# Subtractions of the low parts of the layer score rows moved from GpSimd to VectorE

### What is the reference?

```python
# attention block: 12 heads of 32
q, k, v = x @ Wq + bq, x @ Wk + bk, x @ Wv + bv
scores = where(adj > 0, q @ k.T / sqrt(32) + beta * adj, -9e15)
x = layernorm(x + softmax(scores) @ v)
h = x
for l in range(2):
    m_left, m_right = h @ W_left[l].T, h @ W_right[l].T
    u_left, u_right = h @ m_left.T / sqrt(384), h @ m_right.T / sqrt(384)
    u = u_left * adj_tri + u_left * diag_mask + u_right * adj_tri.T
    e = exp(u) * adj                         # the score rows of a layer
    attention = e / (sum(e, axis=2) + 1e-10)
    ctx = attention @ (h @ W_lin[l].T + b_lin[l])
    h = relu(norm(ctx) * ln_a[l] + ln_b[l])  # (ctx - mean) / (std + 1e-3)
x = layernorm(x + h)
```

### What was edited?

The sixteen `row_lo` subtractions (four in each slot) leave GpSimd's program and enter VectorE's, each at a fixed place among masking, weighing and splitting. Operands and semaphores stay the same.

```diff
@@ vector @@
+        def row_lo(k, t):
+            dve.wait_ge(e_hi, k * NT + t + 1)
+            nc.vector.tensor_tensor(slot_e(k)[:, 1, t, :], e_row[t % 3][:, :], slot_e(k)[:, 0, t, :].bitcast(F32),
+                                    ALU.subtract).then_inc(e_lo, 1)
+
@@ slots 0 to 2 @@
             feature_lo(k + 1, 1)
             mask_row(k, 2)
             feature_lo(k + 1, 2)
+            row_lo(k, 0)
             weigh_row(k, 2)
             mask_row(k, 3)
+            row_lo(k, 1)
             side_lo(k + 1, DC)
             weigh_row(k, 3)
-            for r in range(DC + 1, 3 * DC):
+            row_lo(k, 2)
+            side_lo(k + 1, DC + 1)
+            row_lo(k, 3)
+            for r in range(DC + 2, 3 * DC):
                 side_lo(k + 1, r)
@@ slot 3 @@
         weigh_row(k, 1)
         mask_row(k, 2)
+        row_lo(k, 0)
         weigh_row(k, 2)
         mask_row(k, 3)
+        row_lo(k, 1)
+        weigh_row(k, 3)
+        row_lo(k, 2)
         value_lo(k, 0)
-        weigh_row(k, 3)
+        row_lo(k, 3)
         for n in range(1, NT):
             value_lo(k, n)
@@ gpsimd @@
-        def row_lo(k, t):
-            pool.wait_ge(e_hi, k * NT + t + 1)
-            nc.gpsimd.tensor_tensor(slot_e(k)[:, 1, t, :], e_row[t % 3][:, :], slot_e(k)[:, 0, t, :].bitcast(F32),
-                                    ALU.subtract).then_inc(e_lo, 1)
             if k == 1:
                 layer_weight_lo(5)
-            for t in range(NT):
-                row_lo(k, t)
             if k == 0:
                 diagonals(1)
```

### Where does the old version spend its time?

How to read it: one execution, slowest core, us unless ns; L and a number is a source line. 1 busy time by engine, 2 the same in 40 slices (tenths; PEclk the granted TensorE clock), 3 DMA queues, 4 the chain that set the end, 5 groups by cost and what they waited for, 6 DMA issues and landing times.

```text
span 335.4 us, 5649 instructions; the slowest of 8 cores (333.2 to 335.4 us)
## 1 busy us (share of the span) xinstructions
PE 300.9 (90%) x1940; PEld 252.0 (75%) x1940; DVE 243.6 (73%) x575; ACT 188.7 (56%) x392; POOL 126.8 (38%) x132
## 2 busy tenths in 40 slices
PE   1769999999999888999999999999899999999940
PEld 0558867887778546678689879998699987989840
DVE  2699677978978787777639953588555784599696
ACT  3578987979878867787641543137311363033531
POOL 2027447960001810053041368634251051554555
PEclk9979999999999959999999999999999999999995
DMA  6664775694433277000029200200000000000022
GB/s 141 188 136 117 160 186 130 162 285 110 105 78 86 54 151 246 0 4 1 2 83 189 98 2 0 70 2 1 0 2 0 2 1 0 2 0 1 2 94 94
DMA packets 18140, 25.02 MB, mean 75 GB/s; under 512 B 3392, under 2 KB 11072, under 8 KB 18112
## 3 DMA queue, kind: packets, MB, share of 16 engines
q1 hardware_dynamic: 18112, 24.66, 28.9%
HBM read 14.95 MB, written 1.57 MB: 49 GB/s over the span
## 4 chain that ended last, share of the span: by engine, by line
PE 61%; DVE 17%; ACT 7%; issue 6%; DMA 4%; POOL 2%; SPq 2%; POOLq 0%; DVEq 0%; ACTq 0%
PE bank L475 12%; PE bank L627 11%; PE bank L696 7%; PE bank L491 7%; PE bank L442 6%; PE bank L652 6%; PE bank L468 5%; PE bank L678 4%; PE bank L449 3%; DVE e_row L1110 3%; DMA x_raw<-in_xT 2%; ACT e_row L834 2%; DMA y<-in_Wv 2%; DVE sm L1004 2%; SPq L388 1%
## 5 line engine op out<-in xcount | busy, mean ns | idle before, releaser
L789 ACT ACTIVATE sm<-sm,least 128x512 f32<-128x512 f32 x96 | 69.5, 724 | 13.6 <-DVE least L1004 12.6
L1004 DVE CUSTOM_DVE_ANT_0 sm<-bank,bias 128x512 f32<-128x512 f32 x96 | 65.2, 684 | 11.2 <-PE bank L468 10.3
L475 PE MATMUL bank<-ident,sm 128*128 128x128 f32 x384 | 59.3, 278 | 4.3 <-DVE pT L1013 4.0
L475 PEld LDWEIGHTS bank<-ident,sm 128*128 128x128 f32 x384 | 46.3, 142 | 20.6 <-issue 8.5
L468 PE MATMUL bank<-k_stack,q_stack 96*128 96x512 f32 x96 | 42.4, 442 | 4.8 <-DMA q_stack<-q_hi_part 4.8
L1013 DVE COPY pT<-bank 128x512 f32<-128x512 f32 x48 | 33.0, 687 | 13.8 <-PE bank L475 13.8
L442 PE MATMUL bank<-xs,weights 128*128 128x512 f32 x108 | 35.5, 449 | 7.4 <-ACT xs L766 7.4
L797 ACT COPY pT<-bank 128x512 f32<-128x512 f32 x48 | 27.7, 578 | 14.0 <-PE bank L475 13.7
L627 PE MATMUL bank<-xs,weights 128*128 128x512 f32 x108 | 29.9, 409 | 1.9 <-DVE m_left L1081 1.4
L1406 POOL TENSOR_TENSOR e_part<-e_row,e_part 128x512 fp32r<-128x512 f32 x12 | 17.0, 1417 | 37.6 <-ACT e_part L839 37.6
L1370 POOL TENSOR_TENSOR weights<-x_raw,weights 128x1152 fp32r<-128x1152 f32 x3 | 8.0, 2682 | 58.3 <-ACT weights L807 58.3
(11 more groups left out here) (143 smaller groups left out, 587.6 us busy)
## 6 DMA issues: line engine op xcount, KB each, us to landing
q_stack<-q_hi_part SPq DMA_DIRECT2D x48, 64.0 KB, 2.0
k_stack<-k_hi_part SPq DMA_DIRECT2D x40, 64.0 KB, 2.1
aT<-in_adjT SPq DMA_DIRECT2D x2, 1024.0 KB, 7.7
x_raw<-in_xT SPq DMA_DIRECT2D x6, 256.0 KB, 4.8
y<-in_x SPq DMA_DIRECT2D x2, 768.0 KB, 8.4
q_stack<-q_lo_part SPq DMA_DIRECT2D x20, 64.0 KB, 2.4
bias<-in_adj SPq DMA_DIRECT2D x2, 512.0 KB, 7.8
bias<-in_adj SPq DMA_DIRECT2D x1, 1024.0 KB, 10.0
```

The lines of the kernel that those rows point to most:

```text
L475: last = nc.tensor.transpose(ps_t[T % 2][:, m * P:(m + 1) * P], sm[:, T % RING, m * P:(m + 1) * P], ident[:, :])
L789: nc.scalar.activation(tile, tile, ACT.Exp, bias=least[:, T % RING:T % RING + 1], scale=-1.0, accum_out=sums[G % 2][:, n, j:j + 1]).then_i ...
L1004: nc.vector.tensor_tensor_reduce(out=sm[:, T % RING, :], in0=ps_s[T % 3][:, :], in1=bias[u][:, t // HG, :], scale=1.0, scalar=BIG, op0=ALU ...
```

### What were the times without the change?

| | before |
|---|---|
| median of the timed runs | 337.16 us (336.66 lowest) |
| time of the profiled execution | 337.15 us |
| span of its slowest core (others 333.2 to 334.9) | 335.4 us |
| granted TensorE clock, mean of dies 0 and 1 | 0.970 and 0.978 |
| busy: PE, DVE, ACT, POOL | 300.9, 243.6, 188.7, 126.8 us |
| chain that ended last | PE 61%, DVE 17%, ACT 7%, issue 6%, DMA 4%, POOL 2% |
| of it DVE e_row L1110, ACT e_row L834 | 3% and 2% |

### Did it help?

| | before | after |
|---|---|---|
| median of the timed runs | 337.29 us | 333.39 us |
| profiled execution, its own time | 337.15 us | 333.38 us |
| span of its slowest core | 335.4 us | 331.7 us |
| busy: DVE, POOL | 243.6, 126.8 us | 244.4, 107.3 us |

The account below looks back on a forecast made before the run. TensorE was taken to bound most of a slot, a VectorE and ScalarE chain the stretch from masking row 2 to the next slot's first side. Savings of 0.3 + 0.7 + 0.7 + 1.6 = 3.3 us gave 333.9 us, range 332.2 to 336.0.

Parts of the forecast that it names:

- The held instructions: VectorE's copies (up to 1289 ns) and weighings (up to 1596) are held off while GpSimd runs on the same memory.
- Slots 1 and 2, 0.7 us each: Weighing frees about 0.9 us, copy 0.97; two subtractions before the first side cost about 0.6 each; 0.6 to 0.7 saved.
- The other subtractions hide among the sides: In slots 1 and 2, the other two subtractions fall among sides, where VectorE has gaps, and should hide.
- Slot 0, 0.3 us gained: Only copies of rows 2 and 3 are stretched; GpSimd's diagonals now run among the masks; 0.3 us saved.
- Slot 3, 1.6 us: Three stretched instructions vanish, value parts bound context near 313.8, GpSimd's deviation comes about 1.5 us earlier; 1.6 us saved.
- The sum: Over slots 0 to 3, 0.3 + 0.7 + 0.7 + 1.6 = 3.3 us saved, so 333.9 us.
- The way to a slower end, 340.4 us: GpSimd not the cause, or diagonals and sides collide with VectorE: 4.8 us lost in four chains, less about 1.6.

### Why the prediction came out right, and where it missed

The main cause of the gain is that VectorE no longer waits inside its instructions while GpSimd works on score rows. With the subtractions on VectorE and GpSimd given equal-sized subtractions on unused memory at the old places, the kernel took 340.14 us, 0.74% over the kernel before, instead of 333.39 us; the predicated copy of slot 1 went from 0.30 us back to 1.03 us. Of the 3.17 us gained, slots 1 and 2 gave 1.75 in this way and slot 3 about 0.5; 0.8 came from the order of two VectorE instructions in slot 3 and about 0.4 from GpSimd reaching its closing work there sooner, and slot 0 lost 0.26. In the run with unused memory, the collision cost by stretches 5.6 us in the four slots, and a lower TensorE clock that followed it on four cores 1.6 us; that kernel also ran the diagonals late, worth 0.85 us the other way, which makes 6.4 of the 6.8 us between the two profiled executions.

- **The held instructions (right).** The prediction read, in slot 1, the copy's 1.27 us and the weighing's 1.58 us, both under a GpSimd subtraction, as VectorE held off by GpSimd. With no such subtraction the copy of slot 1 took 0.30 us and the weighing 0.69. By the Trainium skill, page "SBUF — State Buffer", section "Who interferes with whom", a VectorE instruction with two SBUF inputs contends with a GpSimd instruction that reads SBUF, and the later one is fully blocked until the first has finished. The traces agree: before the change a copy begun 0.17 us into a GpSimd subtraction ended 0.16 us after it (235.81 and 235.65). Where VectorE came first it was GpSimd that took longer: its subtraction at 231.28, begun 0.02 us into a VectorE split with both inputs in SBUF, took 1.82 us in place of 1.28:

```profile
231.26 0.69 DVE L1075 TENSOR_TENSOR xs<-h_f,xs 128x512 fp32r<-128x512 f32 x1
```

An instruction that reads one operand from PSUM, feature_lo of slot 0, took its usual 0.69 us under a pair of GpSimd subtractions:

```profile
188.03 2.79 POOL L1406 TENSOR_TENSOR e_part<-e_row,e_part 128x512 fp32r<-128x512 f32 x2 [4.84 <-ACT e_part L839]
...
188.47 0.69 DVE L1075 TENSOR_TENSOR hT<-bank,hT 128x512 fp32r<-128x512 f32 x1
...
190.06 0.92 DVE L1110 COPY_PREDICATED e_row<-pick_low,e_diag 128x128 f32<-128x128 uint32 x1
```

- **Slots 1 and 2, 0.7 us each (right, slightly low).** The prediction freed 0.97 us of a copy and 0.9 us of a weighing, and charged 0.6 us for each of two subtractions. The stretches from the first mask to the first side fell by 0.86 and 0.89 us. The copy's part is as summed: in slot 1 from the start of the copy to the first side_lo 1.18 us before and 0.81 after, with one subtraction now in between, 0.37 us gained. The weighing's part was underrated: from the end of the copy of row 2 to the masking of row 3 it went from 2.20 us (231.36 to 233.56) to 1.71 (231.02 to 232.73), 0.49 us gained and not 0.3. Before, the weighing began at 232.06, just after its exponential ended at 232.02, so about 0.2 us of VectorE's time ahead of it was free; the added subtraction fills it, and so costs about 0.4 us there, not 0.6. TensorE's idle time ahead of its work for the next slot's sides fell with it, from 1.45 to 0.58 us in slot 1.
- **The other subtractions hide among the sides (right).** From the first side_lo to the next slot's first mask the stretches are the same to 0.01 us, although in slots 0 to 2 each now holds two more VectorE instructions.
- **Slot 0, 0.3 us gained (wrong, with the sign reversed).** It lost 0.26 us. The prediction named GpSimd's diagonal instructions for graph 1, which move up among the masks, and then gave them almost no price, and it overlooked that they now run beside the layer norm ahead of the masks. Four instructions of that layer norm took 2.23 us in place of 1.65, and a copy 0.62 in place of 0.30. With the diagonals held back until the low parts of slot 0 were done, the stretch took 12.21 us: 0.59 us under before, so without them the gain would have been about twice the forecast.
- **Slot 3, 1.6 us (right in size, 1.68 measured; the path only in part).** With the subtractions of slot 3 alone moved, the kernel took 335.6 us, ratio 0.9957. The prediction put the gain to three held instructions and to the last low part's end, and let the last value part bound the context about 1.2 us earlier than the last low part had; counted from the slot's first mask the two ends did come so (15.86 us for the low part before, 14.66 for the value part after). But the new order was part of the change and had no term of its own: weighing row 3 ahead of the first value part, with all subtractions still on GpSimd, gives 0.80 us. And the prediction left the deviation behind both closing inverses, while after the change the first of them had long run (at 301.67) and only the second was left in the tail, worth about 0.4 us; the deviation's own input was ready at 313.59, and it started at 314.58, right behind that second inverse. That 1.6 came so near 1.68 without these two parts priced is in part luck.
- **The sum.** 3.3 us forecast, 3.17 us in the stretches: slots 1 and 2 gave 0.35 more together, slot 0 took 0.56 more than forecast, so the closeness owes something to errors that cancel. The way to a slower end, 340.4 us, needed the long instructions to be VectorE's own, or diagonals and sides to collide with its added work. The long instructions were not its own, and the sides did not collide; the diagonals did, for 0.85 us in slot 0.

### What carries over to other kernels?

A VectorE instruction that is far longer than others of its form, and that ends just after a GpSimd instruction on the timeline, was in this kernel waiting, not working; its excess is counted as busy time, and here paid for most of the work moved to VectorE. What leaves an in-order engine lets the work behind it start earlier, so ask at once where that work will now run and whom it will hold: here it gained about 0.4 us where closing work got out of the tail, and cost 0.85 us where diagonals ran into VectorE's layer norm and masks, which a single wait in front of them gave back. Measure such shifts by stretches between fixed instructions, which agree within 0.05 us over the cores, where total times cannot tell them apart.

### What did the runs show of the hardware beyond what was expected?

The tensor-scalar instructions of the layer norm (SBUF to SBUF, one large input) are also drawn out beside GpSimd, 2.23 us for four in place of 1.65. And the same gap in TensorE's work can leave the clock of one core alone and lower it on another: after 2.15 us (core 1) and 2.17 us (core 0) of idle time in slot 1 of the run with spare work on GpSimd, core 1 was granted 0.62 of full speed over the next 4 us, between its two levels of 1.2 and 2.4 GHz, and lost 1.6 us, while core 0 kept 1.00 in the same program. Why the cores differ is not shown.
